# Value units beside the first stage and the FFN tiles, key units beside the gate's chain and the product stage, keys split in natural layout and turned by DMA

### Which function is being tuned?

```python
q1, q2 = fake_quant(x1, ...), fake_quant(x2, ...)      # x1 from x (512 rows of 512), x2 the context
x = x + jnp.matmul(q1, q2)
...
wg, wu, wd = (block_qdq_weight(w) for w in (w_gate, w_up, w_down))   # 1376 x 512 each
xq = act_qdq(x)                                        # x after a layer norm
up = act_qdq(jnp.einsum('bsh,ih->bsi', xq, wu))
gate = act_qdq(jnp.einsum('bsh,ih->bsi', xq, wg))
sig = fixed_qdq(jax.nn.sigmoid(gate), sigmoid_scale)
gate = act_qdq(gate * sig)
o = act_qdq(gate * up)
x = x + jnp.einsum('bsi,hi->bsh', o, wd)
...
q = rmsnorm((hidden_states @ q_proj_w.T)..., q_norm_w)  # 32 heads of 128
k = rmsnorm((cross_attention_states @ k_proj_w.T)..., k_norm_w)   # 8 heads, 1024 context rows
v = (cross_attention_states @ v_proj_w.T)...
attn = jax.nn.softmax(jnp.einsum('bhqd,bhkd->bhqk', q, k) * scale + attention_mask)
x = x + (attn @ v) @ o_proj_w.T
```

### What does the change do?

Nine value units run right behind the quantised matmul, four between the up tiles and three in the first gate tiles. Five key units run between the down weights' chunks in the sigmoid stage, and eleven in the product stage. A key unit is normalised on ScalarE from PSUM, four copies with the scale of each head, split as it lies in two float16 pieces (`ks`, two buffers), and each unit is turned by one DMA transpose into `kt`. The weight of the key norm is multiplied into that of the query norm. The scaling of the turned context moves from GpSimd to ScalarE, the first splits of the attention's weights move behind the first down chunks, and loops of the front are unrolled on ScalarE and GpSimd. Cut (blank lines left out, and long runs of removed lines, which stand in the kernel above):

```diff
-        kt = [carve(40, (HK, KV), F16), carve(56, (HK, KV), F16)]
+        kt = carve(40, (2 * HK, KV), F16)
         vv = [carve(72, (MT, HK * DH), F16), carve(88, (MT, HK * DH), F16)]
...
-        s16 = carve(130, (2, TOK), U16)
+        s16 = carve(10, (2, TOK), U16)
         og = [carve(150, (FT, TOK), F16), carve(161, (FT, TOK), F16)]
...
-        sq0 = carve(182, (2, D))
-        kn0 = carve(186, (1, D))
-        vf = carve(24 - 16, (2, D))
+        sq0 = carve(16, (2, D))
+        ks = carve(20, (2, R, 2 * DH), F16)
+        kn0 = carve(8, (1, D))
+        vf = carve(182, (2, D))
         sig = carve(12, (2, TOK))
...
-                sp.dma_start(kw_raw, kv_w[c]).then_inc(in_kw, 16)
+                sp.dma_start(kw_raw, kv_w[(c + 2) % KW]).then_inc(in_kw, 16)
...
-            plain_loop(sp, RAW, FT, ring)
+            plain_loop(sp, RAW, FT + 5, ring)
             kw_load(3)
-            plain_loop(sp, FT, NCH, ring)
-            sp.wait_ge(v_ps, 2 * MT)
+            plain_loop(sp, FT + 5, NCH, ring)
+            def turn_k(u):
+                c, m = u // MT, u % MT
+                sp.wait_ge(k_lo, u + 1)
+                sp.dma_start_transpose(kt[:, 2 * R * c:2 * R * (c + 1), m * P:(m + 1) * P],
+                                       ks[:, u % 2].rearrange("p a b -> p (a b)")).then_inc(k_tr[u % 2], 16)
+            for u in range(2 * MT - 2):
+                turn_k(u)
+            sp.wait_ge(k_ps, 2 * MT)
             sp.dma_start(aq_raw[:, 0], wq[0]).then_inc(in_aq, 16)
+            turn_k(2 * MT - 2)
             sp.dma_start(ao_raw[:, 0], wo[0]).then_inc(in_ao, 16)
+            turn_k(2 * MT - 1)
             sp.wait_ge(d_ps, NT)
...
-            g.wait_ge(in_ctt, 16)
...
             def ct_low(k):
...
                 scale_back(n)
-                if more:
+                if n + 2 < NCH:
                     divide(n + 2)
...
             def v_low(u):
...
-                g.tensor_tensor(cols(one(vv[1], m), c * D, D), one(vf, u % 2), cols(one(vv[0], m), c * D, D),
+                g.tensor_tensor(cols(vv[1][:, m], c * D, D), vf[:, u % 2], cols(vv[0][:, m], c * D, D),
                                 ALU.subtract).then_inc(v_lo, 1)
-            def down_turn(i, more=True):
...
+            def k_pow(u):
+                g.wait_ge(k_ms, u + 1)
+                if u >= 2:
+                    g.wait_ge(k_nm, u - 1)
+                g.tensor_tensor(rk[:, u % 2], ss[:, u % 2], nh[:, 0:R], ALU.pow).then_inc(k_rs, 1)
+            def k_low(u):
+                g.wait_ge(k_hi, u + 1)
+                g.tensor_tensor(ks[:, u % 2, :, DH:2 * DH], quarters(kn0[:, 0]), ks[:, u % 2, :, 0:DH],
+                                ALU.subtract).then_inc(k_lo, 1)
+            ct_low(0)
+            for k in range(KD):
+                kw_scale(0, k)
+            for k in range(1, KD):
+                ct_low(k)
+            for k in range(KD):
+                kw_low(0, k)
+            rstd(1)
+            divide(0)
+            divide(1)
+            v_low(0)
+            for k in range(KD):
+                kw_scale(1, k)
+            divide(2)
+            v_low(1)
+            kw_low(1, 0)
+            kw_low(1, 1)
+            v_low(2)
+            kw_low(1, 2)
+            kw_low(1, 3)
+            v_low(3)
+            scale_back(0)
+            for u in range(4, MT + 1):
+                v_low(u)
+            weights(1)
+            weights(2)
+            for k in range(KD):
+                kw_scale(2, k)
+                if k < KD - 1:
+                    weights(3 + k)
+            for j in range(1, 5):
+                weights(2 * j + 4)
+                v_low(MT + j)
+                kw_low(2, j - 1)
+                weights(2 * j + 5)
+            for u in range(MT + 5, 2 * MT):
+                v_low(u)
+                weights(u + 1)
+            for k in range(KD):
+                weights(2 * MT + 1 + k)
+                kw_scale(3, k)
+            for k in range(2):
+                weights(2 * MT + 5 + k)
+                kw_low(3, 2 * k)
+                kw_low(3, 2 * k + 1)
...
             weights(2 * FT + 1)
...
-            v_low(0)
...
+            for i in range(2, FT - 1):
+                weights(2 * FT + 1 + i)
+                u = i // 2 - 2
+                if i % 2 == 0 and u >= 0:
+                    k_pow(u)
+                    if u >= 1:
+                        k_low(u - 1)
+            for u in range(3, 2 * MT):
+                k_pow(u)
+                k_low(u - 1)
+            k_low(2 * MT - 1)
             def attention_split(g_, part, half, between=None):
...
-            for part in range(2):
...
             def hidden_rstd(t):
...
-            for t in range(NT - 1):
-                hidden_rstd(t)
+            attention_split(0, 0, 0)
+            attention_split(0, 0, 1)
+            hidden_rstd(0)
+            hidden_rstd(1)
+            attention_split(0, 1, 0)
+            hidden_rstd(2)
             def q_pow(u):
...
             hidden_rstd(NT - 1)
+            attention_split(0, 1, 1)
             attention_step(0, 0, False)
...
             for k in range(KD):
+                copy(ctx_t_raw[:, k], ctx_t_raw[:, k], SX).then_inc(ct_sc, 1)
                 a.wait_ge(ct_sc, k + 1)
...
-            kw_high(1)
             def hidden_high(n, scale):
...
+            def v_out(u):
+                c, m = u // MT, u % MT
+                src = bank(2 + u % 2 if u < MT else 4)
+                a.wait_ge(v_ps, u + 1)
+                copy(cols(vv[0][:, m], c * D, D), src, 1.0 / SW)
+                if u >= 2:
+                    a.wait_ge(v_lo, u - 1)
+                copy(vf[:, u % 2], src, 1.0 / SW).then_inc(v_cp, 1)
             def k_square(u):
...
-                if not isinstance(u, int) or u >= 2:
+                if u >= 2:
                     a.wait_ge(k_ms, u - 1)
-                a.activation(one(sq0, u % 2), bank(u % KB), ACT.Square).then_inc(k_sq, 1)
+                a.activation(sq0[:, u % 2], bank(3 + u % KB), ACT.Square).then_inc(k_sq, 1)
             def k_high(u):
-                a.wait_ge(k_t, u + 1)
...
+                a.wait_ge(k_rs, u + 1)
+                if u >= 1:
+                    a.wait_ge(k_lo, u)
+                for h in range(R):
+                    ins = copy(kn0[:, 0, h * DH:(h + 1) * DH], bank(3 + u % KB)[:, h * DH:(h + 1) * DH],
+                               rk[:, u % 2, h:h + 1])
+                ins.then_inc(k_nm, 1)
+                a.wait_ge(k_nm, u + 1)
+                if u >= 2:
+                    a.wait_ge(k_tr[u % 2], 16 * (u // 2))
+                copy(ks[:, u % 2, :, 0:DH], quarters(kn0[:, 0])).then_inc(k_hi, 1)
+            v_out(0)
+            round_weights(0)
+            v_out(1)
+            round_weights(1)
+            kw_high(1, [0, 1])
+            v_out(2)
+            kw_high(1, [2, 3])
+            round_weights(2)
+            for u in range(3, MT - 1):
+                v_out(u)
+            hidden_high(0, 1.0)
+            v_out(MT - 1)
+            v_out(MT)
...
+            def tile_turn(n, dst):
                 weight_high(n + 1)
...
-                tile_out(n, gate, sx4)
...
+                tile_out(n, dst)
+            weight_high(0)
+            for n in range(FT):
+                tile_turn(n, up)
+                if n >= 4 and n % 2 == 0:
+                    v_out(MT + n // 2 - 1)
+                if 3 <= n < 3 + KD:
+                    kw_high(2, [n - 3])
+            for n in range(FT, 2 * FT):
+                if n == FT + 4:
+                    a.wait_ge(v_lo, 2 * MT)
+                tile_turn(n, gate)
+                if n < FT + 3:
+                    v_out(MT + 5 + n - FT)
+                if FT + 6 <= n < FT + 6 + KD:
+                    kw_high(3, [n - FT - 6])
...
             a.wait_ge(par_ready, 3)
-            def down_turn(i, more=True, rounds=True):
-                if not isinstance(i, int) or i >= 2:
+            for i in range(FT):
+                if i >= 2:
                     a.wait_ge(gs_done, i - 1)
...
-                if more:
+                if i < FT - 1:
                     weight_high(2 * FT + i + 1)
-                    if rounds:
...
+                if i < FT - 3:
+                    round_weights(2 * FT + i + 3)
+                u = i // 2
+                if i % 2 and u < 5:
+                    k_square(u)
+                elif i % 2 == 0 and u >= 2:
+                    k_high(u - 2)
+            for u in range(5, 2 * MT):
+                k_square(u)
+                k_high(u - 1)
+            k_high(2 * MT - 1)
             def attention_high(g_, part, k):
...
-            for part in range(2):
...
             def out_high(i):
...
             plain_loop(a, 0, FT, out_high)
+            for k in range(4):
+                attention_high(0, 0, k)
+            for i in range(2):
+                a.wait_ge(k_tr[i], 16 * MT)
             def tile_high(t):
...
             tile_high(0)
+            attention_high(0, 1, 0)
```

(146 more changed lines are left out.)

94 lines of the change are left out of this document (11 added, 83 removed).

### What does the profiler show before the change?

One profiled execution on the slowest core, in us unless ns is written; L12 is line 12 of the kernel. 1 busy time (PEld: TensorE's weight loads), 2 busy tenths in 40 slices (PEclk: granted clock), 3 DMA queues, 4 the chain that ended last, 5 costly groups with the idle time before them and its releaser, 6 DMA issues.

```text
span 850.9 us, 14600 instructions
## 1 busy us (share of the span) xinstructions
PE 731.1 (86%) x3507; PEld 347.9 (41%) x3507; DVE 672.0 (79%) x1406; ACT 494.8 (58%) x900; POOL 498.7 (59%) x476
## 2 busy tenths in 40 slices
PE   0379969698784199799999999999999888999998
PEld 0134534344331044344444444444444354444443
DVE  6977758788899947788888888888888868666665
ACT  3443446665993214677777777777777636555541
POOL 2953636744786402688888888888885333444340
PEclk9779969899998599899999999999999989999998
DMA  7210013122102003667766666666655521333311
GB/s 314 84 62 0 2 38 122 51 72 64 38 12 100 0 0 135 136 149 176 189 144 147 144 146 143 146 145 146 144 97 98 111 64 43 106 111 111 111 37 49
DMA packets 147601, 84.84 MB, mean 100 GB/s; under 512 B 137185, under 2 KB 137441, under 8 KB 144626
## 3 DMA queue, kind: packets, MB, share of 16 engines
q1 hardware_dynamic: 147570, 84.47, 38.7%
HBM read 49.85 MB, written 1.05 MB: 60 GB/s over the span
## 4 chain that ended last, share of the span: by engine, by line
PE 67%; DVE 14%; ACT 5%; issue 4%; POOL 4%; DMA 3%; DVEq 1%; SPq 1%; ACTq 1%; POOLq 0%
PE ps L914 21%; PE ps L915 21%; PE ps L916 21%; ACT arena L619 4%; DVE arena L1279 3%; DMA arena<-in_ctx_t 2%; DVE arena L1273 1%; DVE arena L1276 1%; PE ps L1127 1%; DVE dsc L1276 1%; DVE mm L1514 1%; DVE arena L1542 1%; DMA arena<-arena 1%; PE ps L981 1%; POOL arena L426 1%
## 5 line engine op out<-in xcount | busy, mean ns | idle before, releaser
L914 PE MATMUL ps<-arena 128*128 128x512 f16 (+2 forms) x996 | 384.2, 386 | 28.6 <-POOL arena L430 11.1
L915 PE MATMUL ps<-arena 128*128 128x512 f16 (+2 forms) x996 | 384.1, 386 | 0.0
L916 PE MATMUL ps<-arena 128*128 128x512 f16 (+2 forms) x996 | 383.1, 385 | 0.0
L619 ACT ACTIVATE arena<-arena 128x512 f32 (+7 forms) x372 | 247.2, 691 | 137.2 <-POOL arena L577 29.6
L914 PEld LDWEIGHTS ps<-arena 128*128 128x128 f16 (+1 forms) x996 | 99.3, 100 | 145.3 <-issue 23.4
L1279 DVE SCALAR_TENSOR_TENSOR arena<-ps,arena 128x512 f32<-128x512 f32 (+2 forms) x182 | 123.2, 703 | 33.3 <-ACT arena L619 25.9
L916 PEld LDWEIGHTS ps<-arena 128*128 128x128 f16 (+1 forms) x996 | 99.5, 100 | 121.1 <-issue 8.6
L915 PEld LDWEIGHTS ps<-arena 128*128 128x128 f16 (+1 forms) x996 | 99.2, 100 | 109.6 <-issue 7.0
L577 POOL TENSOR_SCALAR arena<-arena,rden 128x512 f32<-128x512 f32 x128 | 114.9, 898 | 25.5 <-DVE rden L1644 16.3
L1273 DVE TENSOR_TENSOR arena<-arena 128x512 f16<-128x512 f32 (+2 forms) x146 | 108.7, 779 | 5.3 <-ACT arena L619 4.8
L814 ACT ACTIVATE arena<-arena,mneg 128x512 f32<-128x512 f32 x124 | 88.5, 714 | 36.4 <-DVE mneg L1624 36.4
(11 more groups left out here) (128 smaller groups left out, 699.0 us busy)
## 6 DMA issues: line engine op xcount, KB each, us to landing
arena<-in_moe_w SPq DMA_DIRECT2D x18, 768.0 KB, 4.4
arena<-in_ffn_w SPq DMA_DIRECT2D x33, 256.0 KB, 2.7
arena<-in_wq SPq DMA_DIRECT2D x8, 1024.0 KB, 5.3
arena<-in_wo SPq DMA_DIRECT2D x8, 1024.0 KB, 5.5
arena<-in_kv_w SPq DMA_DIRECT2D x4, 1024.0 KB, 5.0
arena<-in_ctx SPq DMA_DIRECT2D x1, 2048.0 KB, 9.2
arena<-in_ctx_t SPq DMA_DIRECT2D x1, 2048.0 KB, 13.6
arena<-arena SPq DMA_TRANSPOSE x128, 3.3
```

The lines of the kernel that those rows point to most:

```text
L619: return a.activation(out_, in_, ACT.Copy, scale=scale, bias=bias)
L914: pe.matmul(out_, lhs[0], rhs[0], start=first, stop=False)
L915: pe.matmul(out_, lhs[0], rhs[1], start=False, stop=False)
L916: return pe.matmul(out_, lhs[1], rhs[0], start=False, stop=last)
```

### How long did it take before?

| | |
|---|---|
| time, median of 3 runs | 855.61 us (851.84 to 856.36) |
| the profiled execution's own time, and its span | 852.7 us, 850.9 us |
| busy: TensorE, VectorE, ScalarE, GpSimd | 731.1, 672.0, 494.8, 498.7 us |
| 80 to 100 us (key stage): TensorE, VectorE busy, granted clock | 20.00, 14.92 us, 1.00 |
| 120 to 140 us (up tiles): TensorE, VectorE, granted clock | 18.93, 14.35 us, 0.93 |
| 220 to 240 us (sigmoid stage): TensorE, VectorE, ScalarE | 15.58, 18.63, 18.09 us |
| 260 to 280 us (product stage): TensorE, VectorE, granted clock | 4.59, 19.79 us, 0.74 |
| 300 to 320 us (down product): TensorE, VectorE | 20.00, 7.50 us |

### What was predicted before the run?

Stages ahead of attention were each taken as ended by a different engine: TensorE the key stage, VectorE the product stage. Terms -47 + 10 + 0 + 2 + 10 + 1 = -24 us from 855.6 gave about 832 us, range 818 to 847.

### What happened to the run time?

Change in run time: -2.4%.

The changed kernel takes 832.87 us (median of 4 runs, 831.86 to 834.77) against 855.49 us of the kernel before, a ratio of 0.9758 with a 95% interval of 0.9734 to 0.9782. The profiled execution has a span of 831.0 us; the one of before, 850.9 us, was among that kernel's fastest, so the two traces differ by 19.9 us and the medians by 22.6.

What follows compares the result with a forecast made beforehand.

Steps and rivals of the forecast that it cites:

- First chunk: Ahead of the up tiles: first weight chunk turned near 70 us instead of 117.1, 47 us saved on the path.
- Up tiles: Four value units of 2.6 us partly absorbed, GpSimd's 1.27 us subtraction ahead of the next weight chunk: +10 us.
- Gate tiles: Three value units there cost about what the fourth weight split did before: 0.
- Sigmoid stage: TensorE loses ten units of work, but nearly full VectorE gets five key means: +2 us.
- Product stage: VectorE's alone; eleven key means join, each a 0.69 us reduction and small scaling, near 0.9 us: +10 us.
- Ahead of the scores: Before the attention's scores: waiting for the last DMA turn, +1 us.
- The side of the loss: Key unit every 5 us (product stage +28), up tiles stalled 1 us more each: about 861 us; slower by over 0.5%: 0.05.
- Everything behind: Attention and experts, after the scores begin: no term in the forecast's sum.

### Why was the prediction right, and where its steps were off?

The forecast was 832 us, from 855.6, and the kernel takes 832.87 us. **The main cause** is the first chunk: between the finished hidden state (64.2 us) and the first weight chunk (114.0 us) stood the products of twelve key units and the turns of all sixteen. With one value unit there (65.6 to 68.2 us) the chunk follows at 68.2 us. That is 45.8 us, of which the later stages give back 25.9 us by the profiled executions (850.9 and 831.0 us) and some 23 by the medians. The forecast had -47 and +23. That the sum came out within 1 us is partly luck. By the profiled executions the change is -19.9 us and not -24: the terms below missed by +1.2, -0.9, +5.4, -1.3, -3.5, +1.0 and +2.2 us, and the profiled execution of the kernel before was 2.8 us below its median.

Two parts of the gain can be told apart. With all sixteen value units ahead of the first chunk, none beside the FFN tiles and the keys late as in the changed kernel, the kernel took 842.69 us: 12.8 of the 22.6 us are there already. Moving seven of these units beside the FFN tiles gave the other 9.8, and 5.3 of them lie in the sigmoid stage, which had the lower granted clock (0.70 instead of 0.80) with all the values ahead.

- **First chunk, forecast -47, measured -45.8.** The size held since two errors partly cancelled: I took 117.1 us for the first chunk's turn, which was the second's (the first was at 114.0), and put the new one at 70 us instead of 68.2. I took TensorE's pace of 3.03 us a unit as what ends the key stage; the last 8.9 us, from 105.1 us on, were the last key units' round through four engines, with TensorE waiting 1.66 to 2.11 us for each of three turns. With all sixteen value units ahead and no such round the first chunk came at 86.8 us. So 19 us came from moving seven units on, and 27 from the rest: by an estimate 8.9 the round with its three turns, 5.7 the other thirteen turns (13 x 0.44), 5.6 the earlier start of the units (37.2 instead of 42.8 us), and 7.0 left over, which go with a granted clock of 1.00 ahead of the chunk instead of 0.88. No run separates these four.
- **Up tiles, forecast +10, measured +9.1.** The +10 was a judgement and not a sum, and its start was off: I took 3.03 us as what TensorE needs for a tile, but it was busy for 3.70 us of each (40.73 us for 11, at a clock of 0.90), so that less could be absorbed. TensorE's busy time grew by 5.8 us and its idle time by 3.3. The idle part is GpSimd's order, as I had argued: with the next chunk scaled ahead of the subtractions the stage took 50.1 us instead of 54.3, and the kernel 829.12 us.
- **Gate tiles, forecast 0, measured +5.4.** This step failed. I let three value units stand for the fourth weight split that stopped the old gate stage. TensorE's waits for GpSimd there were 9.0 us before and are still 5.9 us, while its busy time grew from 38.10 to 44.53 us. The three units' work was not free: without any value unit in it the stage took 50.5 us instead of 53.8. Why that is still 2.1 us above the 48.4 of before stays open; the granted clock was 0.86 there against 0.93.
- **Sigmoid stage, forecast +2, measured +0.7.** The small number hides a loss that I had not thought of. Ten units fewer left TensorE busy for 27.5 of 50.8 us, and its granted clock fell from 1.00 to 0.80, so that part of its work ran at 1.2 GHz instead of 2.4 (the twelve products of one key unit took 5.07 us, those of a later one 2.59), and ScalarE waited 4.4 us for key units. With 92 matmuls added there that nothing reads, the clock was 0.93 and the stage 48.9 us. A variant with all value units ahead of the first chunk had 56.1 us at 0.70, and with the same matmuls the same 48.9 us at 0.97. This agrees with the Trainium skill, "TensorE: Matmul & The Clock Gate", Part 1, by which the clock follows how busy TensorE has been. The amount of work in the stage alone doesn't give the number: with the same 111 matmuls recorded there, four variants were granted 0.70 to 0.83.
- **Product stage, forecast +10, measured +6.5.** The term was mis-sized in both parts. VectorE's list did get 0.69 us and a small scaling per chunk, but its old operations became 8.9 us shorter, since by the timelines GpSimd's subtractions and its splits of the attention's weights no longer run beside the scalings and hardly beside the products. And its list is not what sets the pace: a key unit passes every 3.13 us because ScalarE's four copies (1.14 us), the high part (0.63) and GpSimd's subtraction (1.15) go round one buffer. With two buffers the stage took 35.0 us instead of 37.7.
- **Ahead of the scores, forecast +1 for the last DMA turn, measured +2.0.** The turns are not the cause: no engine is seen waiting for one between 264.8 and 312.9 us. What lengthened the start of the attention, where the first split of its weights now stands, was not tried.
- **The side of the loss**, a key unit every 5 us: the round holds one for 3.13 us, less than ScalarE, GpSimd and the DMA would need in a row, since the stations of neighbouring units overlap.
- **Everything behind, forecast unchanged.** The attention is, at 337.5 us; the experts took 2.2 us more with the same list and the same mean clock of 0.97. Four other variants had 180.4 to 180.9 us there, and the two with TensorE filled in the sigmoid stage 179.2 and 178.9; the cause stays open.

The relief of TensorE by the DMA turn is not what pays in the product stage: with 64 transposes added to TensorE again, 40 of them there, the stage took the same 37.7 us, and the kernel 833.66 us. For the other 24, in the sigmoid stage, the price isn't settled: that stage took 54.2 us instead of 50.8 at a granted clock of 0.75, while the up tiles took 1.6 us less. What pays is that no key round stands ahead of the first weight chunk, and that only nine value units do.

### What carries over to other kernels?

Ahead of a stage that others wait for, put the work whose results nobody needs soon and that has no round through other engines; put work with a long round where another engine sets the pace. When TensorE loses work in a stage that it doesn't set, look at its granted clock there: the few units that are left can take twice as long (here 5.07 us instead of 2.59) and become the wait. And when a piece joins an in-order list, place it behind the operation that another engine waits for; here that order alone shortened one stage by 4.2 us.

### What did the runs show of the hardware?

Work for nothing made a stage faster: 92 added matmuls took the sigmoid stage from 56.1 to 48.9 us, with the granted clock up from 0.70 to 0.97. In the changed kernel the same matmuls took the stage from 50.8 to 48.9 us, at 0.93 instead of 0.80.

VectorE and GpSimd hold each other up. The timeline of the kernel before in its product stage:

```profile
266.42 1.25 POOL L521 TENSOR_TENSOR arena<-arena  x1 [1.24 <-ACT arena L619]
266.59 0.08 DVE L1542 DVE_READ_ACCUMULATOR2_ANT mm<- 128x1 f32 x1
266.59 1.36 DVE L1276 TENSOR_SCALAR arena<-arena,aqp 128x512 int32<-128x512 f32 x1
```

The scaling takes 1.36 us here and ends 0.28 us after GpSimd's subtraction does. Of the eleven scalings in that stage six ran beside a subtraction of GpSimd and took 1.36 to 1.37 us, two beside one of its scalings and took 0.83 us, and three nearly or quite alone took 0.54 to 0.55. In the changed kernel no scaling runs beside a subtraction of GpSimd: its mean fell from 1.04 to 0.54 us, and that of the product with two SBUF inputs from 1.00 to 0.69 us, while the reduction stayed (0.67 and 0.68 us). The other side can pay too: GpSimd's small power operation, 1.01 us in the key stage of before, takes 1.35 us there on average. The timeline of the changed kernel shows both cases:

```profile
239.97 1.01 POOL L486 TENSOR_TENSOR rk<-ss,nh 128x4 f32<-128x4 f32 x1 [0.25 <-DVE ss L1279]
240.21 0.69 DVE L1522 CUSTOM_DVE_ANT_0 arena<-arena 128x512 f32<-128x512 int32 x1 [0.32 <-issue]
242.97 0.69 DVE L1522 CUSTOM_DVE_ANT_0 arena<-arena 128x512 f32<-128x512 int32 x1
243.10 1.43 POOL L486 TENSOR_TENSOR rk<-ss,nh 128x4 f32<-128x4 f32 x1 [0.25 <-DVE ss L1279]
```

Nine of the eleven began 0.12 to 0.17 us behind the start of VectorE's product and took 1.38 to 1.43 us. The one that began ahead of it, and the one with no product near, took 1.01. The product kept 0.68 to 0.69 us in every case.

The Trainium skill, "SBUF — State Buffer", section "Who interferes with whom", has the rule: GpSimd shares a port pair with VectorE that is locked for a whole instruction, scalings can contend for it, operations with two SBUF inputs contend with GpSimd's reads, and reductions don't. The durations of the product stage here agree.
